# The first scan stage of a vision tower: two state chunks per instruction, and the output product on GpSimd

**Trace summary.** The page is one execution under the profiler, slowest core; times in us unless marked ns, Lnnn a source line. Parts: engine busy times, 40 slices in busy tenths (PEclk is TensorE's granted clock), DMA queues, the critical chain, the costliest instruction groups (busy, mean ns, idle before and its releaser), DMA issues. The chain is left out here.

```text
span 3635.9 us, 43669 instructions
## 1 busy us (share of the span) xinstructions
PE 2617.7 (72%) x11238; PEld 1834.8 (50%) x11238; DVE 1699.3 (47%) x3302; ACT 994.1 (27%) x2186; POOL 651.7 (18%) x731
## 2 busy tenths in 40 slices
PE   7874888898899799697655555439999321779964
PEld 4642665653455466345333333329999111468832
DVE  2455443313899622207599999421111376111143
ACT  1242111134333322315644444212222110112201
POOL 0001000100000010000033333331110457012273
PEclk9776665697899899898799999659999655889986
DMA  4033000111000120000000000025554100035366
GB/s 169 39 123 108 0 0 0 46 45 68 0 0 0 33 72 6 17 0 8 4 1 0 0 0 0 13 68 157 146 151 122 45 23 9 0 99 146 108 65 61
DMA packets 81208, 177.49 MB, mean 49 GB/s; under 512 B 31507, under 2 KB 48610, under 8 KB 80802
## 3 DMA queue, kind: packets, MB, share of 16 engines
q1 hardware_dynamic: 60832, 147.86, 13.3%
q0 software_dynamic: 14720, 21.63, 4.7%
q10 hardware_dynamic: 5600, 7.38, 0.6%
HBM read 125.04 MB, written 51.77 MB: 49 GB/s over the span
## 5 line engine op out<-in xcount | busy, mean ns | idle before, releaser
L2583 PE MATMUL psum<-scratch,full 96*128 96x192 f32 (+1 forms) x2048 | 369.4, 346 | 39.3 <-ACT scratch L2614 39.3
L2583 PEld LDWEIGHTS psum<-scratch,full 96*128 96x128 f32 (+1 forms) x2048 | 362.0, 200 | 44.1 <-issue 43.7
L2650 DVE TENSOR_TENSOR scratch<-scratch,psum 128x192 f32<-128x192 f32 (+1 forms) x256 | 90.6, 354 | 540.5 <-ACT scratch L2624 540.5
L1972 POOL TENSOR_TENSOR scratch<-scratch 128x576 f32<-128x576 f32 x128 | 180.2, 1408 | 661.1 <-DVE scratch L2024 646.0
L2024 DVE TENSOR_TENSOR_SCAN scratch<-scratch 128x864 f32<-128x864 f32 x128 | 262.3, 2049 | 0.7
L1183 PE MATMUL psum<-scratch,weights 128*96 128x288 f32 x768 | 239.9, 437 | 20.3 <-DVE scratch L1249 20.3
L1925 PE MATMUL psum<-scratch,identity 128*128 128x288 f32 x768 | 216.4, 419 | 24.3 <-POOL scratch L1972 24.3
L1955 ACT ACTIVATE scratch<-full,rates 128x280 f32 x384 | 174.8, 518 | 124.2 <-DVE scratch L2024 121.6
L452 PE MATMUL psum<-full,weights 96*116 x384 | 137.7, 523 | 86.1 <-DVEq L480 44.6
L2554 POOL DMA_INDIRECT scratch<-rows,scratch x100 | 91.1, 911 | 589.6 <-DMA scratch<-tokens 551.8
L1925 PEld LDWEIGHTS psum<-scratch,identity 128*128 128x128 f32 x768 | 142.2, 197 | 64.5 <-issue 16.2
(11 more groups left out here) (395 smaller groups left out, 4605.4 us busy)
## 6 DMA issues: line engine op xcount, KB each, us to landing
full<-a_w SPq DMA_DIRECT2D x84, 576.0 KB, 5.8
y<-zeros SPq DMA_DIRECT2D x30, 1152.0 KB, 6.9
full<-f_W SPq DMA_DIRECT2D x16, 576.0 KB, 4.0
full<-f_Wgate SPq DMA_DIRECT2D x22, 348.0 KB, 3.5
full<-f_Wup SPq DMA_DIRECT2D x22, 348.0 KB, 4.2
full<-f_Wdown SPq DMA_DIRECT2D x22, 348.0 KB
y<-scratch ACTq DMA_DIRECT2D x50, 144.0 KB, 4.3
scratch<-patches SPq DMA_DIRECT2D x8, 864.0 KB, 4.5
```

Source lines behind the costliest of these rows:

```text
L1972: nc.gpsimd.tensor_tensor(s[f"y{q % 2}"][:, OWN:C, :], s[f"h{q % 2}"][:, OWN:C, :], s[f"c{q % 2}"].broadcast_to([128, C - OWN, N]), ALU.mu ...
L2583: last = nc.tensor.matmul(m.psum[0:chunk, (j * chunks + k) % 4, q * TILE:q * TILE + TILE], wt[:, c, k * chunk:k * chunk + chunk], s[f"x{j} ...
```

**Starting point.**

| what | value |
|---|---|
| time, median of 3 runs | 3628.75 us (3627.4 to 3631.44) |
| span of the profiled execution | 3635.9 us |
| its first and last scan (VectorE, L1243) begin at | 923.8 and 1214.1 us |
| scan of 128x288, L1243, x192 | 143.7 us, 748 ns each |
| output matmuls, L1183, x768 | 239.9 us, 437 ns each |
| decay, ScalarE, L1213, x192 | 101.3 us, 528 ns each |
| GpSimd in this stage | no work |

**Reference program.**

```
rate[d,n]   = -softplus(log_lambda[d,n])
h[d,n,t]    = exp(rate[d,n] * delta[d,t]) * h[d,n,t-1] + delta[d,t] * B[n,t]      h = 0 before token 0
y[d,n,t]    = h[d,n,t] * C[n,t]
out[:,t]    = Wout @ y[:,:,t] + bout          residual h += out
```

**Modification.** Two chunks form a pair, and the scan, the inputs, the decay's tile and the output product each cover both (128 x 576). The product by C moves from VectorE to GpSimd, which reads C from a ScalarE copy of the spread rows. The spread of B and that of C get semaphores of their own; B's PSUM tiles are held twofold by pair, C's once. VectorE computes the inputs two pairs ahead of the scan, and adds the residual of a group behind the first scan of the next. The spread stays two pairs ahead of the output matmuls.

```diff
 def scan_block(nc, m, w, load, delta, coef, rates):
 
 
-    CH = 24
-    s = carve(m.scratch[:], {f"{k}{j}": (128, (N,), F32) for j in range(2) for k in ("a", "b", "h", "y")}
+    PAIRS, HALF_PAIRS = 12, 8
+    s = carve(m.scratch[:], {f"{k}{j}": (128, (2, N), F32) for j in range(2) for k in ("a", "b", "h", "c", "y")}
               | {"pick": (96, (32,), BF16), "picks": (96, (16, 128), BF16)})
-    names = ("act_turn", "pick", "zero", "spread", "a", "b", "scan", "y", "out", "sum")
+    names = ("act_turn", "pick", "zero", "spread_in", "spread_out", "a", "b", "scan", "c", "y", "out", "sum")
     sems = signals(nc, "scan", *names)
     S = dict(zip(names, sems))
     bl = lambda t: t.rearrange("p (b l) -> p b l", l=L)
-    part = lambda q: 0 if q < STATES else 1
+    flat = lambda t: t.rearrange("p a t -> p (a t)")
+    part = lambda p: 0 if p < HALF_PAIRS else 1
+    inputs_at = lambda p: 2 * (p % 2)
     with nc.Block() as block:
         @block.sync
         def _(sp):
@@ -1175,50 +1177,78 @@
             pe.wait_ge(m.loaded, m.due)
             pe.wait_ge(S["pick"], 2)
             with pe.Fori(0, GROUPS) as i:
-                def out(q):
-                    pe.wait_ge(S["y"], CH * i + q + 4)
-                    if q == 0:
+                def pick(p, r, k):
+                    q = 2 * p + r
+                    if q < STATES:
+                        return s["pick"][:, 16 * k + q:16 * k + q + 1].broadcast_to([96, 128])
+                    return s["picks"][:, 8 * k + q - STATES, :]
+
+                def out(p):
+                    pe.wait_ge(S["y"], PAIRS * i + p + 3)
+                    if p == 0:
                         pe.wait_ge(S["sum"], 2 * i + 2)
-                    for c in range(2):
-                        last = nc.tensor.matmul(m.psum[0:P, 6 + c, 0:N], w["Wout"][:, q, c * P:c * P + P],
-                                                s[f"y{q % 2}"], start=q == 0, stop=q == CH - 1)
+                    for r in range(2):
+                        for c in range(2):
+                            last = nc.tensor.matmul(m.psum[0:P, 6 + c, 0:N], w["Wout"][:, 2 * p + r, c * P:c * P + P],
+                                                    s[f"y{p % 2}"][:, r, :], start=p == 0 and r == 0,
+                                                    stop=p == PAIRS - 1 and r == 1)
                     last.then_inc(S["out"], 1)
 
-                def spread(q):
-                    pe.wait_ge(S["y"], CH * i + q + 1)
-                    for k in range(2):
-                        if part(q) == 0:
-                            pick = s["pick"][:, 16 * k + q:16 * k + q + 1].broadcast_to([96, 128])
-                        else:
-                            pick = s["picks"][:, 8 * k + q - STATES, :]
-                        last = nc.tensor.matmul(m.psum[:, 2 * (q % 3) + k, 0:N], pick, coef[:, span(i, N)],
+                def spread(p):
+                    pe.wait_ge(S["b"], PAIRS * i + p + 1)
+                    for r in range(2):
+                        last = nc.tensor.matmul(m.psum[:, inputs_at(p) + r, 0:N], pick(p, r, 0), coef[:, span(i, N)],
                                                 start=True, stop=True)
-                    last.then_inc(S["spread"], 1)
+                    last.then_inc(S["spread_in"], 1)
+                    pe.wait_ge(S["c"], PAIRS * i + p + 1)
+                    for r in range(2):
+                        last = nc.tensor.matmul(m.psum[:, 4 + r, 0:N], pick(p, r, 1), coef[:, span(i, N)],
+                                                start=True, stop=True)
+                    last.then_inc(S["spread_out"], 1)
 
                 spread(0)
                 spread(1)
-                for q in range(CH):
-                    if q + 2 < CH:
-                        spread(q + 2)
-                    out(q)
+                for p in range(PAIRS):
+                    if p + 2 < PAIRS:
+                        spread(p + 2)
+                    out(p)
 
         @block.scalar
         def _(act):
             act.sem_inc(S["a"], 2)
+            act.sem_inc(S["c"], 1)
             act.wait_ge(S["zero"], 2)
             with act.Fori(0, GROUPS) as i:
-                for q in range(CH):
-                    act.wait_ge(S["scan"], CH * i + q + 1)
+                for p in range(PAIRS):
+                    act.wait_ge(S["scan"], PAIRS * i + p + 1)
                     own_wait(act, S["act_turn"])
-                    nc.scalar.activation(bl(s[f"a{q % 2}"])[:, :, 1:L], bl(delta[:, part(q), span(i, N)])[:, :, 1:L],
-                                         ACT.Exp, scale=rates[:, q:q + 1]).then_inc(S["a"], 1)
+                    for r in range(2):
+                        q = 2 * p + r
+                        last = nc.scalar.activation(bl(s[f"a{p % 2}"][:, r, :])[:, :, 1:L],
+                                                    bl(delta[:, part(p), span(i, N)])[:, :, 1:L],
+                                                    ACT.Exp, scale=rates[:, q:q + 1])
+                    last.then_inc(S["a"], 1)
+                    act.wait_ge(S["spread_out"], PAIRS * i + p + 1)
+                    act.wait_ge(S["y"], PAIRS * i + p + 1)
+                    nc.scalar.activation(s[f"c{p % 2}"], m.psum[:, 4:6, 0:N], ACT.Copy).then_inc(S["c"], 1)
+
+        @block.gpsimd
+        def _(pool):
+            pool.sem_inc(S["y"], 2)
+            with pool.Fori(0, GROUPS) as i:
+                for p in range(PAIRS):
+                    pool.wait_ge(S["c"], PAIRS * i + p + 2)
+                    pool.wait_ge(S["scan"], PAIRS * i + p + 3)
+                    pool.wait_ge(S["out"], PAIRS * i + p + 1)
+                    nc.gpsimd.tensor_tensor(s[f"y{p % 2}"], s[f"h{p % 2}"], s[f"c{p % 2}"], ALU.mult
+                                            ).then_inc(S["y"], 1)
 
         @block.vector
         def _(dve):
-            dve.sem_inc(S["y"], 3)
             dve.sem_inc(S["scan"], 2)
             dve.sem_inc(S["out"], 2)
             dve.sem_inc(S["sum"], 2)
+            dve.sem_inc(S["b"], 2)
             dve.wait_ge(m.loaded, m.due)
             nc.vector.tensor_copy(s["pick"], w["pick"]).then_inc(S["pick"], 1)
 
@@ -1227,32 +1257,42 @@
                                   ).then_inc(S["pick"], 1)
             for j in range(2):
 
-                nc.vector.memset(bl(s[f"a{j}"])[:, :, 0:1], 0.0).then_inc(S["zero"], 1)
-            with dve.Fori(0, GROUPS) as i:
-                def inputs(q):
-                    dve.wait_ge(S["spread"], CH * i + q + 1)
-                    dve.wait_ge(S["scan"], CH * i + q + 1)
-                    nc.vector.tensor_tensor(s[f"b{q % 2}"], delta[:, part(q), span(i, N)],
-                                            m.psum[:, 2 * (q % 3), 0:N], ALU.mult).then_inc(S["b"], 1)
-
-                inputs(0)
-                for q in range(CH):
-                    dve.wait_ge(S["a"], CH * i + q + 3)
-                    dve.wait_ge(S["b"], CH * i + q + 1)
-                    dve.wait_ge(S["y"], CH * i + q + 2)
-                    nc.vector.tensor_tensor_scan(s[f"h{q % 2}"], s[f"a{q % 2}"], s[f"b{q % 2}"], 0.0, ALU.mult,
-                                                 ALU.add).then_inc(S["scan"], 1)
-                    if q + 1 < CH:
-                        inputs(q + 1)
-                    dve.wait_ge(S["scan"], CH * i + q + 3)
-                    dve.wait_ge(S["out"], CH * i + q + 1)
-                    nc.vector.tensor_tensor(s[f"y{q % 2}"], s[f"h{q % 2}"], m.psum[:, 2 * (q % 3) + 1, 0:N],
-                                            ALU.mult).then_inc(S["y"], 1)
-                dve.wait_ge(S["out"], CH * i + CH + 2)
+                nc.vector.memset(s[f"a{j}"].rearrange("p r (b l) -> p r b l", l=L)[:, :, :, 0:1], 0.0
+                                 ).then_inc(S["zero"], 1)
+
+            def add(g):
+                dve.wait_ge(S["out"], PAIRS * g + PAIRS + 2)
                 for c in range(2):
-                    h = m.h[:, c, span(i, N)]
+                    h = m.h[:, c, span(g, N)]
                     nc.vector.scalar_tensor_tensor(out=h, in0=m.psum[0:P, 6 + c, 0:N], scalar=w["bout"][:, c:c + 1],
                                                    in1=h, op0=ALU.add, op1=ALU.add).then_inc(S["sum"], 1)
+
+            def group(i, first):
+                def inputs(p):
+                    dve.wait_ge(S["spread_in"], PAIRS * i + p + 1)
+                    dve.wait_ge(S["scan"], PAIRS * i + p + 1)
+                    nc.vector.tensor_tensor(s[f"b{p % 2}"],
+                                            delta[:, part(p):part(p) + 1, span(i, N)].broadcast_to([128, 2, N]),
+                                            m.psum[:, inputs_at(p):inputs_at(p) + 2, 0:N], ALU.mult
+                                            ).then_inc(S["b"], 1)
+
+                inputs(0)
+                inputs(1)
+                for p in range(PAIRS):
+                    dve.wait_ge(S["a"], PAIRS * i + p + 3)
+                    dve.wait_ge(S["b"], PAIRS * i + p + 3)
```

(12 more changed lines are left out.)

**Estimate beforehand.** The prediction took a ring of waits through the engines, 6.1 us for two pairs, to bound the stage. With its edge a group takes 39.2 us against 36.9, eight cost 18 us more: 3647 us, range 3620 to 3662.

**Effect.** The kernel now needs 1.2% more time.

The changed kernel takes 3674.12 us (median of 4 runs, 3672.24 to 3680.43) against 3628.07 us before: 46 us more, a ratio of 1.012 with a 95% interval of 1.0101 to 1.0139. The forecast, 3647 us, had the side right and the size too small.

What follows compares the result with a forecast made beforehand.

Steps and rivals of the forecast that it cites:

- The output product on GpSimd lengthens a path through all engines: Steady state: spread, inputs, scan, GpSimd product, output matmuls and handovers take 6.1 us for two pairs, 3.05 for one against 2.74.
- VectorE, relieved of a quarter of its work: VectorE in the stage: without the output product, a pair leaves a scan of 1.25 and inputs of 0.68, 1.93 us.
- The rival: Ring not closed: TensorE's 2.5 us sets the pair, group about 34 us, kernel some 3606; chance of over 0.2% faster 0.18.
- A group takes 39.2 us: Whole group with its edge: 4.7 us to first output matmul, pair 1's at 6.7, five turns of 6.1, 2.0; against 36.9.
- The residual sum inside the next group is within that: Group's edge: the residual sum hidden in the next group is covered by the 18 us more reckoned for eight groups.

**Why the prediction was half right.**

The main cause of the 46 us is a ring of waits that the change closed: TensorE spreads B for a pair only behind the output matmuls of the pair three before it; the inputs wait for that spread, the scan of the pair just before stands behind those inputs on VectorE, GpSimd's product waits for the scan, and TensorE's output matmuls for the product. With B spread one pair earlier, and nothing else changed, the kernel took 3644.4 us instead of 3674.1, and this stage 302.6 us instead of 338.5 (295.3 before).

- *The output product on GpSimd lengthens a path through all engines, and this sets the pair.* Right, and close in size: 6.1 us for two pairs were forecast, 6.02 to 6.03 measured, against 5.5 before. That the product is on it was shown by halving it: 0.60 us off the product took 0.62 us off two pairs.
- *VectorE, relieved of a quarter of its work, is no longer what counts.* Right: its busy time in the stage fell from 275 to 202 us while the stage grew by 43.
- *If the ring did not close, TensorE's 2.5 us would set the pair and the kernel would take 3606 us.* The rival's premise was wrong, and opening the ring did not bring its price either. With B spread one pair earlier a pair took 2.70 us, because scan and product cannot overlap (1.29 and 1.41 us by turns), and the kernel 3644 us. That is still 13 us more than before by their ratio, though a pair is 0.06 us shorter than before: the group's edge has grown, and a group takes 37.5 us against 36.7. Only with half of the product left out as well did the pair reach TensorE's limit, 2.43 us, and a group the 34 us that the rival had reckoned (34.1).
- *A group takes 39.2 us: 4.7 us from the last output matmul to the next group's first, pair 1's at 6.7, five turns of 6.1, and 2.0.* This is the step that failed; groups took 42.2 us on average. In the group that begins at 1085.28 us of the span the same four pieces measured 5.0, 4.1, 30.4 and 1.9 us, 41.4 in all. The mis-sized term is the second, output matmuls of pair 0 to those of pair 1: 4.1 us against 2.0. Part of it was left out of the sum: TensorE's four spread matmuls between the two, 0.5 us. Most of the rest is TensorE's clock. TensorE had been idle for 1.8 us, and the granted clock then fell to its lower level, so that eight output matmuls took 3.1 us instead of 2.0. With spare matmuls in the idle stretches the clock stayed at 1.00, this piece took 2.7 us, and a group 40.06 us. So the clock is worth 2.1 of the 3.0 us that were missing per group, and 14 us in the stage. It costs most where it falls twice: the groups of 43.2 and 43.4 us lost it again near their end (0.72 on average from 1080 to 1086 us of the span), and from the output matmuls of their third last pair to the next group's first spread they took 9.8 us instead of 8.1.
- *The kernel before pays the edge too.* Its granted clock fell as well at five of the seven edges between its groups, behind 2.5 us of idle time (at one of them to 0.63 and 0.52 in two windows of 2 us). A group took 36.9 to 37.0 us where it fell and 35.8 where it did not, so that about 0.8 us of the clock's cost, an estimate from these, is within the 36.9 us that the forecast compared with. The forecast therefore set a measured group that held this cost against one built from parts at full clock, and came out 3 us per group too low: eight groups make 24 us, nearly the whole of the 27 us by which 3647 fell short of 3674. A check was at hand: by the forecast's own figures what a group takes beyond its 12 pairs would have shrunk from 4.0 to 2.6 us, while the way through the engines became longer. It grew, from 3.6 to 6.0.
- *The residual sum inside the next group is within that.* Not settled. By the timeline the sum delays the start of pair 1's scan by 0.9 us and the first output matmul of a group by 0.2 us. Without it that scan would begin 0.8 us before the end of pair 0's product and be stretched, so that its end would come only some 0.2 us earlier, an estimate from the stretched scans. What putting the sum back alone would bring was not tried.

Where the 43 us of the stage lie: 12 pairs at 3.02 instead of 2.76 us are 3.1 us of a group, and its edge has grown by 2.4 us, of which the clock makes some 1.3 (2.1 us of a group now, about 0.8 before). With B spread one pair earlier the stage was 36 us shorter, more than the 12 x 0.32 us of the pairs make for eight groups (31 us); the rest lies at the edges and was not taken apart.

Here are the lines for the end of a group in the changed kernel (timeline), where scan and product meet even with the ring closed. The last two scans follow each other without inputs between them:

```profile
949.31 1.41 POOL L1243 TENSOR_TENSOR scratch<-scratch 128x576 f32<-128x576 f32 x1 [1.83 <-DVE scratch L1285]
...
950.68 2.60 DVE L1285 TENSOR_TENSOR_SCAN scratch<-scratch 128x576 f32<-128x576 f32 x2
...
952.11 3.72 POOL L1243 TENSOR_TENSOR scratch<-scratch 128x576 f32<-128x576 f32 x2 [1.39 <-DVE scratch L1285]
954.52 3.64 PEld L1192 LDWEIGHTS psum<-scratch,weights 128*96 128x96 f32 x16 [2.05 <-POOL scratch L1243]
```

The two products from 952.11 take 3.72 us, not 2.81: the first waits some 0.9 us for the second scan, and TensorE with it.

**What to carry to other kernels.**

Taking work from the busiest engine shortens a stage only if no ring of waits is longer than that engine's work: before moving an operation, follow one item through every engine back to where it started, add the handovers, and divide by the number of items in flight. Instructions that an engine issues in order are links of such a ring, and reordering them can give back much of the loss for nothing (here a spread one pair earlier gave back 30 of 46 us). When a stage is built of groups, time one whole group from parts at its edge too, with TensorE's clock as the trace shows it behind idle time, and check the method on the kernel before.

**What the runs showed of the hardware.**

- A VectorE scan of two SBUF tensors and a GpSimd product of two SBUF tensors do not run side by side. Whichever comes second waits: the scan was stretched from 1.35 to 1.93 us, or the product from 1.40 to 2.3. A VectorE product with one operand in PSUM was not disturbed (0.75 us either way).
- GpSimd's product is not quite in proportion to its size: 1.41 us for 128x576, 0.80 us for 128x288.
- TensorE's granted clock fell to its lower level behind idle stretches of only 1.8 us that followed others of 0.5 and 0.7 us, at six of the seven edges between the changed kernel's groups, within 1 us of the moment at which the work began again, and was back at 1.00 within some 5 us. Equal edges differ: in the kernel before it fell behind five of seven idle stretches of 2.5 us and not behind the other two. Thirty spare matmuls per group kept it at 1.00 from the second group on.
